# A fused attention and FP8 layer on eight cores: x taken in four lots, max units in pairs, Exp's table loaded ahead of V's copies

## The chip, the cores and the metric

The kernel runs on all 8 cores of one Trainium2 chip. Each core works alone on its share of the rows; nothing passes between cores. The time is device microseconds of the slowest core, from launch to end, so one late core sets it.

## The reference

For x of shape (2, 1024, 128) in float32, with 16 heads of 8:

```
xn    = layernorm(x)                                  # over the last axis, eps 1e-5
Q,K,V = xn @ WQ, xn @ WK, xn @ WV                     # 16 heads of 8
score = Q K^T / sqrt(8) + causal mask
attn  = softmax(score) V @ WO
dense = fp8(xn / s_in) @ fp8(kernel / s_k) * s_in*s_k + bias   # xn rounded to bf16 first
out   = x + attn + dense
```

The maximum of every score row is taken off before exp, and the causal mask is minus infinity above the diagonal.

## The kernel before, in words

**Share of a core.** Four cores share one batch. A core takes every fourth row as its 256 queries (`xq`, 2 tiles of 128 rows, QT = 2) and needs all 1024 rows as keys (`xk`, 8 tiles, KT = 8), so it normalises 10 tiles. Queries stand first in all tensors (tiles 0 and 1), keys behind them (tiles 2 to 9).

**Prologue.** x is loaded in three pieces (CHUNKS): 2 query tiles, 4 key tiles, 4 key tiles, from the queues of SyncE (SP) and ScalarE (ACT). VectorE (DVE) takes bn_stats (L523) and bn_aggr (L529) of a lot; ACT takes the square root (L424); DVE the reciprocal (L535) and the normalised tile (L286), one of the ten tiles being left to GpSimd (POOL_TILES). There are two lots: tiles 0 to 5 and tiles 6 to 9. TensorE (PE) transposes a piece (`turn_x`, L667), ACT copies it to `xnT` (L429), PE projects it (`project`, L677 to L681), and the result is copied to `qk` (L435, L437 on ACT; the second half of the first four key tiles on DVE, L558). While the first x travels, PE runs 14 matmuls on a zeroed tile (`WARM`, L657). DVE then cuts the queries of the first four heads into `q_first` (L554).

**Splitting into bf16 terms.** For the heads beyond the first four, q and k are split into three bf16 terms: ACT rounds (`cut_part`, L447), POOL subtracts (`take_rest` L385, `take_low` L389). DMAs spread the terms over partitions: `spread_queries` (L295) and `spread_keys` (L301), 12 and 6 transfers in all, issued by SP in one fixed order, some by ACT between its own operations. `kr` has two halves, k_loaded[0] and k_loaded[1]; the second half is needed from unit A(1,6) and from score step 1 on.

**Max units (A).** For each group of four heads g there are ten units A(g,i), i from 0 to 9: a unit fills one of the three PSUM banks of a ring (A_RING = 3, banks 4 to 6) with scores of a strip of 32 queries against up to 512 keys, four matmuls of 64 rows by 32 columns (L742), with the mask's matmuls behind them where the unit has a diagonal tile (L748), and DVE reduces the bank to a maximum (`take_max`, L573 and L577). A unit whose number is even takes the upper half of the array's rows for its first two matmuls and the lower for the others; an odd unit does the reverse (`half_of`, L729), so that two units in a row use different parts of the array. Group 0 works in float32 from `qk` and `q_first`, groups 1 to 3 in bf16 from `kr` and `qt`. A unit waits until the unit three places ahead of it in the ring is done with its bank (`wait_bank`, L705).

**The other operations of PE's order.** `T` turns the maxima into rows of the scores (L759, L767; bank of the ring; copied to `qz` by ACT for groups 0 to 2, L502, by DVE for group 3, L310). `S` is one of five steps of scores of a group (L805, mask L811), two PSUM slots; ACT takes exp of it (L492). `V` is one step of probabilities times values (L824), `O` the turn of a group's output (L783, L779), `D` the dense product (L835), `x`, `p`, `v` are the transposition and the projection of the last four key tiles and the two projections of V (L688), copied by ACT (L451). Score step 0 waits for `qz` of its group, step 1 for both copies of V. The whole order is one string (ORDER), which PE, ACT and DVE all follow:

```
ORDER = (
    "AAxAApAAAAAAvAAvATAAASAASASAAVSAVSAVAAVTAVAASASAAVSASAVAVATS"
    "AVSAASVAASSVVTOSOSVSDVVSSVVSVOVVO"
)
```

**ScalarE's tables.** Sqrt's table is loaded at the start (L418). Exp's is loaded at L476, behind `take_v(0)` and `take_v(1)` and ahead of the first `qz`.

**The factors of the dense part.** Three small DVE operations (L563 to L566) stand between the last normalised tile and the first `take_max`.

**The end.** After the last output step: transpositions of the attention's output, WO, the sum with x and dense, and the store.

Of the kernel before, what the change touches and what calls it, by code (L numbers as in the profile page):

```python
# [22 lines left out]
ALU = mybir.AluOpType  # L23
# [9 lines left out]
KT = S // 128  # L33
# [7 lines left out]
C = 512  # L41
# [32 lines left out]
    "AAxAApAAAAAAvAAvATAAASAASASAAVSAVSAVAAVTAVAASASAAVSASAVAVATS"  # L74
    "AVSAASVAASSVVTOSOSVSDVVSSVVSVOVVO"
# [74 lines left out]
def layer_kernel(nc, xk, xq, w_in, wf, s_in, s_k, bias, consts_in, bits_in, out):  # L150
    ctx = ExitStack()
    with ctx:
# [87 lines left out]
        half_projected = sem("half_projected")  # L240
# [3 lines left out]
        qk_half_ready = sem("qk_half_ready")  # L244
# [34 lines left out]
        def proj(n):  # L279
            return ps[:, ([Q_BANK] + K_BANKS)[n], 0:CHUNKS[n][1] * 128]  # L280

# [59 lines left out]
        def _(pool):  # L341
# [6 lines left out]
            pool.wait_ge(rstd_ready, 1)  # L348
# [62 lines left out]
        def _(act):  # L411
            load_x(act, 1, xk[0])
            for n in range(2):
                act.dma_start(w_sb[:, 2 * n:2 * n + 2, :], w_in[:, 2 * n:2 * n + 2, :]).then_inc(w_loaded[n], 16)
            act.dma_start(bits[:], bits_in).then_inc(bits_loaded, 16)
# [5 lines left out]
            def take_std(n):  # L421
                tiles = slice(LOTS[n].start, LOTS[n].stop)
# [3 lines left out]
            def take_xnT(n):  # L426
                first, tiles = CHUNKS[n]
                act.wait_ge(turned, n + 1)
                act.activation(xnT[:, first * 128:(first + tiles) * 128], ps[:, TURN_BANKS[n], 0:tiles * 128], ACT.Copy  # L429
                               ).then_inc(xnT_ready, 1)  # L430

            def take_qk(n):
                act.wait_ge(projected, n + 1)
                if n == 1:
                    act.activation(qk[:, CUTS[1]][:, 0:C // 2], proj(1)[:, 0:C // 2], ACT.Copy).then_inc(qk_ready, 1)  # L435
                else:
# [497 lines left out]
```

## Time and profile before

| what | value |
|---|---|
| median of 3 runs | 63.09 us (62.91 to 63.37) |
| the profiled execution, its own time | 62.89 us |
| its span on the slowest core (core 1), first to last instruction | 61.4 us |
| spans of the eight cores | 60.5 to 61.4 us |
| mean granted clock of the cores | 0.971 to 0.997 |

Times in the rows below are counted from the start of a core's span, in us, and are core 1's unless a group says otherwise. The 1.5 us between the execution's time and the span lie around the instructions.

### The profile page before, as it was taken

The page shows a single profiled execution, that of the slowest core. Times are in us where ns is not written, and L with a number is a line of the kernel's source. Part 1 is how long each engine was busy: PE and PEld are TensorE (multiplying, and loading weights), DVE is VectorE, ACT ScalarE, POOL GpSimd, SP SyncE. Part 2 cuts the span into 40 slices and gives each one's busy share as a digit, 9 for nine tenths or more (in the row PEclk, how much of TensorE's full clock was granted, in tenths as well). Part 3 has the DMA queues.
Part 4 walks back from the last instruction along what each step waited for, and adds up shares of the span by engine and source line. Part 5 has one row for each costly group of instructions (what it writes and reads, how often), then busy time and mean ns, then how long its engine had stood idle before and what let it go on. Part 6 is the DMA issues. An engine that isn't in the chain of part 4 may idle for free.

```text
span 61.4 us, 2566 instructions; the slowest of 8 cores (60.5 to 61.4 us)
## 1 busy us (share of the span) xinstructions
PE 52.5 (86%) x952; PEld 28.0 (46%) x952; DVE 39.2 (64%) x119; ACT 32.1 (52%) x50; POOL 28.6 (47%) x43
## 2 busy tenths in 40 slices
PE   0999678599998999939999999999999999994620
PEld 0333145232132787516544655635576667561410
DVE  2508596899709748876898888995497553024230
ACT  0090127644361403975975159763699489962300
POOL 4998040465517487777786888875000003000000
PEclk9999999999999999999999999999999999999998
DMA  0399611043872984000000000000000000000002
GB/s 0 77 281 153 184 27 28 0 106 84 244 208 61 276 204 116 5 11 0 0 11 0 5 11 0 0 11 0 0 11 0 0 5 11 0 0 11 0 0 85
DMA packets 4460, 3.41 MB, mean 56 GB/s; under 512 B 992, under 2 KB 4192, under 8 KB 4448
## 3 DMA queue, kind: packets, MB, share of 16 engines
q1 hardware_dynamic: 3008, 1.97, 13.3%
q10 hardware_dynamic: 1440, 1.28, 7.4%
q8 instruction: 8, 0.13, 0.9%
q14 instruction: 4, 0.03, 0.3%
HBM read 1.15 MB, written 0.13 MB: 21 GB/s over the span
## 4 chain that ended last, share of the span: by engine, by line
PE 70%; DVE 8%; issue 6%; DMA 6%; ACT 5%; DVEq 0%; ACTq 0%
PE ps L742 21%; PE ps L824 17%; PE ps L805 11%; DMA xs<-xq 6%; PE ps L688 4%; PE ps L748 3%; PE ps L667 2%; DVE stats L523 2%; PE ps L783 2%; PE ps L681 2%; PE ps L759 2%; DVE xn L286 2%; PE ps L811 2%; PE ps L867 1%; PE ps L767 1%
## 5 line engine op out<-in xcount | busy, mean ns | idle before, releaser
L577 DVE TENSOR_REDUCE half_max<-ps 128x1 f32<-128x512 f32 (+1 forms) x32 | 20.0, 652 | 5.5 <-PE ps L748 4.6
L492 ACT ACTIVATE probs<-ps 128x1024 f32<-128x1024 f32 (+1 forms) x20 | 17.9, 938 | 4.0 <-PE ps L811 3.8
L824 PE MATMUL ps<-probs,vr 128*32 128x224 f32 (+7 forms) x256 | 11.2, 292 | 0.0
L742 PE MATMUL ps<-kr,qt 64*32 64x512 bf16 (+3 forms) x144 | 9.2, 331 | 1.0 <-ACT qz L502 0.9
L742 PE MATMUL ps<-qk,q_first 64*32 64x512 f32 (+3 forms) x96 | 7.8, 490 | 1.0 <-DVE qk L558 0.7
L805 PE MATMUL ps<-qz,kr 64*128 64x256 bf16 (+7 forms) x128 | 7.5, 225 | 0.1
L657 PE MATMUL ps<-idle 128*128 128x512 bf16 x14 | 5.5, 579 | 1.6 <-DVE idle L512 1.6
L824 PEld LDWEIGHTS ps<-probs,vr 128*32 128x32 f32 x256 | 5.0, 109 | 3.0 <-issue 2.0
L748 PE MATMUL ps<-bits 64*32 64x128 bf16 x128 | 5.6, 216 | 0.0
L385 POOL TENSOR_TENSOR rest<-qk,parts 128x512 f32<-128x512 f32 (+1 forms) x3 | 3.0, 999 | 5.4 <-ACT parts L447 5.4
L805 PEld LDWEIGHTS ps<-qz,kr 64*128 64x128 bf16 x128 | 3.2, 94 | 4.4 <-issue 4.0
L573 DVE TENSOR_REDUCE half_max<-ps 128x2 f32<-128x256 f32 (+1 forms) x8 | 4.4, 556 | 1.2 <-PE ps L748 0.6
L407 POOL TENSOR_TENSOR dense_bias<-dense,bias_sb 128x256 bf16<-128x256 bf16 x1 | 0.7, 667 | 9.2 <-DVE dense L626 9.2
L742 PEld LDWEIGHTS ps<-kr,qt 64*32 64x32 bf16 x144 | 3.0, 89 | 4.3 <-issue 3.0
L811 PE MATMUL ps<-bits 64*128 64x64 bf16 x64 | 4.3, 189 | 0.0
L742 PEld LDWEIGHTS ps<-qk,q_first 64*32 64x32 f32 x96 | 2.2, 105 | 4.5 <-issue 4.4
L657 PEld LDWEIGHTS ps<-idle 128*128 128x128 bf16 x14 | 1.9, 138 | 4.8 <-issue 4.6
L389 POOL TENSOR_TENSOR parts<-rest,parts 128x512 bf16<-128x512 f32 (+1 forms) x3 | 3.0, 992 | 2.2 <-ACT parts L447 2.2
L344 POOL MEMSET kr<- 128x4096 f32 x1 | 3.5, 3511 | 0.4 <-POOLq L871 0.4
L748 PEld LDWEIGHTS ps<-bits 64*32 64x32 bf16 x128 | 3.3, 93 | 0.8 <-issue 0.6
L429 ACT ACTIVATE xnT<-ps 128x512 f32<-128x512 f32 (+1 forms) x3 | 1.6, 526 | 3.8 <-PE ps L667 3.8
L502 ACT ACTIVATE qz<-ps 128x512 bf16<-128x512 f32 x3 | 1.8, 591 | 3.4 <-PE ps L767 3.4
(89 smaller groups left out, 74.1 us busy)
## 6 DMA issues: line engine op xcount, KB each, us to landing
kr<-parts SPq DMA_DIRECT2D x8, 128.0 KB, 2.7
kr<-parts ACTq DMA_DIRECT2D x4, 128.0 KB, 3.0
xs<-xk ACTq DMA_DIRECT2D x1, 256.0 KB, 3.8
w_sb<-w_in ACTq DMA_DIRECT2D x2, 128.0 KB, 5.1
xs<-xk SPq DMA_DIRECT2D x1, 256.0 KB, 5.8
qt<-parts SPq DMA_DIRECT2D x4, 64.0 KB, 2.4
xs<-xq SPq DMA_DIRECT2D x1, 128.0 KB, 3.7
qt<-parts ACTq DMA_DIRECT2D x2, 64.0 KB, 2.7
```

The source lines that it names most:

```text
L344: pool.memset(kr[:].rearrange("p n a t -> p (n a t)").bitcast(fp32), BF16_ONES).then_inc(rows_set, 1)
L385: pool.tensor_tensor(rest[:, CUTS[n]], qk[:, CUTS[n]], parts[:, 0, CUTS[n]], ALU.subtract).then_inc(rest_ready, 1)
L389: pool.tensor_tensor(parts[:, 2, CUTS[n]], rest[:, CUTS[n]], parts[:, 1, CUTS[n]], ALU.subtract).then_inc(part_ready[2], 1)
L492: act.activation(probs[:, n % P_RING, :].rearrange("p (b c) -> p b c", b=2)[:, :, 0:used], ps_scores[:, n % S_RING, :, 0:used], ACT.Exp, s ...
L573: return dve.tensor_reduce(flat[:, ends[0]:ends[1] + 1:ends[1] - ends[0]], bank[:, 0:2 * 128 * pieces[0][3]].rearrange("p (u k) -> p u k", ...
L577: last = dve.tensor_reduce(flat[:, at:at + 1], bank[:, col:col + 128 * tiles], AX.X, ALU.max, negate=True)
L657: pe.matmul(ps[:, 7, :], idle[:, 0:128], idle[:], start=True, stop=True)
L742: last = pe.matmul(bank[STRIP * n:STRIP * (n + 1), col:col + tiles * 128], queries, keys, start=(m == 0), stop=not masked and m == len(pie ...
L748: last = pe.matmul(bank[STRIP * n:STRIP * (n + 1), col:col + 128], strip_eye[rows, 0:STRIP], mask[rows, :], start=False, stop=col == maske ...
L805: pe.matmul(banks[:, h, at:at + width(t)], tile_keys(2 * g + a, t)[rows], qz[rows, 2 * g + a, STRIP * t:SQ], start=(at == 0), stop=False, ...
L811: last = pe.matmul(banks[:, h, col:col + 2 * width(t)].rearrange("p (a q) -> p a q", a=2)[:, :, 0:STRIP], mask[rows, :], strip_eye[rows, 0 ...
L824: last = pe.matmul(ps_out[32 * j:32 * j + 32, STRIP * t:SQ], vr[:, t, VC * (J * g + j):VC * (J * g + j) + VW], probs[:, n % P_RING, at:at ...
```

## The change

x is taken in four lots: 2 query tiles, 2 key tiles, 2 key tiles, 4 key tiles. Each has a load, a semaphore, its own statistics, square root, reciprocal, normalisation, transposition, projection and copy. The loads are spread anew over the two queues: SP has x 0, x 1, WQ, x 3, the bit tables, then the small tensors; ACT has the constants, x 2, WK, then WV and WO. The tile left to POOL is tile 3 (it was tile 5). DVE's half copy of the first key piece (L558) and its matmul (L678) are gone; ACT copies all four projections. The banks of the prologue are given out anew. The 14 matmuls on the zeroed tile become 9. The factors go behind the max of A(0,3). Exp's table is loaded behind `cut_part(1, 2)`, ahead of `spread_keys(1, 1)` and of V's copies. ORDER has the A units in pairs almost everywhere.

```diff
-    "AAxAApAAAAAAvAAvATAAASAASASAAVSAVSAVAAVTAVAASASAAVSASAVAVATS"
-    "AVSAASVAASSVVTOSOSVSDVVSSVVSVOVVO"
+    "AAxAApAAAAAAvAAAvTAASAASAASAASVAAVVAASVTVAASAASAASVAAVSAAVST"
+    "VVAASAASAASVSVTDSVSVOVSSVOOSVSVVVO"
+FACTORS_AFTER = ("A", 0, 3)
-WARM = 14
+WARM = 9
+LOTS = [(0, QT), (QT, 2), (QT + 2, 2), (QT + KT // 2, KT // 2)]
 CHUNKS = [(0, QT), (QT, KT // 2), (QT + KT // 2, KT // 2)]
-LOTS = [range(0, QT + KT // 2), range(QT + KT // 2, NT)]
-POOL_TILES = [QT + 3]
+LOTS_OF = [1, 3, 4]
+POOL_TILES = [QT + 1]
...
-        TURN_BANKS = [0, 1, 2]
-        Q_BANK, K_BANKS, K_HALF_BANK, V_BANKS = 3, [0, 1], 6, [7, 3]
+        TURN_BANKS, PROJ_BANKS, V_BANKS = [0, 1, 2, 0], [3, 7, 1, 2], [7, 3]
...
             load_x(sp, 0, xq)
-            sp.dma_start(consts[:], consts_in).then_inc(consts_loaded, 16)
-            load_x(sp, 2, xk[1])
+            load_x(sp, 1, xk[0][:, 0:2, :])
+            sp.dma_start(w_sb[:, 0:1, :], w_in[:, 0:1, :]).then_inc(w_loaded[0], 16)
+            load_x(sp, 3, xk[1])
+            sp.dma_start(bits[:], bits_in).then_inc(bits_loaded, 16)
...
-            load_x(act, 1, xk[0])
-            for n in range(2):
-                act.dma_start(w_sb[:, 2 * n:2 * n + 2, :], w_in[:, 2 * n:2 * n + 2, :]).then_inc(w_loaded[n], 16)
-            act.dma_start(bits[:], bits_in).then_inc(bits_loaded, 16)
+            act.dma_start(consts[:], consts_in).then_inc(consts_loaded, 16)
+            load_x(act, 2, xk[0][:, 2:4, :])
+            act.dma_start(w_sb[:, 1:2, :], w_in[:, 1:2, :]).then_inc(w_loaded[1], 16)
+            act.dma_start(w_sb[:, 2:4, :], w_in[:, 2:4, :]).then_inc(w_loaded[2], 16)
...
             take_std(0)
+            take_std(1)
             take_xnT(0)
+            take_std(2)
+            take_qk(0)
             take_xnT(1)
-            take_qk(0)
-            take_std(1)
             cut_part(0, 0)
+            take_xnT(2)
             take_qk(1)
+            cut_part(1, 0)
+            take_qk(2)
+            take_std(3)
             cut_part(0, 1)
-            cut_part(1, 0)
             act.wait_ge(qt_zero, 1)
             spread_queries(act, 1)
-            take_xnT(2)
+            take_xnT(3)
             cut_part(1, 1)
-            take_qk(2)
+            take_qk(3)
             cut_part(0, 2)
             spread_keys(act, 0, 1, [0, 1])
             cut_part(1, 2)
+            act.activation(warm[:], eps[:], ACT.Exp).then_inc(table_loaded, 1)
             spread_keys(act, 1, 1)
             act.wait_ge(vr_set, 2)
             take_v(0)
             take_v(1)
-            act.activation(warm[:], eps[:], ACT.Exp).then_inc(table_loaded, 1)
...
-            take_stats(LOTS[0]).then_inc(stats_ready, 1)
+            take_stats(0)
             take_moments(0)
+            take_stats(1)
             take_rstd(0)
-            normalise(0, LOTS[0])
-            take_stats(LOTS[1]).then_inc(stats_ready, 1)
+            normalise(0)
             take_moments(1)
+            take_stats(2)
+            take_moments(2)
+            take_rstd(1)
+            normalise(1)
+            take_rstd(2)
+            normalise(2)
             dve.wait_ge(consts_loaded, 16)
             dve.wait_ge(qk_ready, 1)
             ...
-            take_rstd(1)
-            dve.wait_ge(half_projected, 1)
-            dve.tensor_copy(qk[:, CUTS[1]][:, C // 2:], ps[:, K_HALF_BANK, 0:C // 2]).then_inc(qk_half_ready, 1)
-            normalise(1, LOTS[1])
+            take_stats(3)
+            take_moments(3)
+            take_rstd(3)
+            normalise(3)
...
             turn_x(0)
+            project(0)
             turn_x(1)
-            project(0)
+            turn_x(2)
             project(1)
+            project(2)
             pe.wait_ge(bits_loaded, 16)
```

The waits follow: the first A unit needs three copies of `qk` (lots 0 to 2), units 6 to 9 of group 0 the fourth. The three operations of the factors are the same as before, called behind A(0,3)'s maximum.

## Rows read from the trace of the kernel before

**Rows 1.** The page: busy time of each engine
```profile
PE 52.5 (86%) x952; PEld 28.0 (46%) x952; DVE 39.2 (64%) x119; ACT 32.1 (52%) x50; POOL 28.6 (47%) x43
```

**Rows 2.** Busy time by stretch: window, length, PE, PEld, DVE, ACT, POOL, clock, DMA
```profile
27.40:46.50 19.10, 19.08 (x522) 10.83 (x526) 15.56 (x35) 12.95 (x17) 11.93 (x19) 1.00 0.02 4
```

**Rows 3.** The chain that ended last: start, length, what
```profile
6.18 0.52 DVE moments L529 x6
...
6.78 0.31 ACT std L424
...
10.31 0.67 PE ps L677 x2
...
11.52 0.44 DVE qk L558
...
28.58 0.41 PE ps L805 x8
...
32.45 0.33 PE ps L742 x4
...
33.35 0.34 PE ps L742 x8
...
45.53 0.11 PE ps L748 x8
```

**Rows 4.** Instructions of PE in order of time (start, length, line, idle before)
```profile
12.09 1.41 PE L742 MATMUL ps<-qk,q_first 64*32 64x512 f32 x16 [0.68 <-DVE qk L558]
...
14.02 2.17 PE L742 MATMUL ps<-qk,q_first 64*32 64x512 f32 x16
...
24.88 0.41 PE L759 MATMUL ps<-qt,bits 128*64 128x512 bf16 x2
25.10 0.44 PE L767 MATMUL ps<-bits,max_parts 128*64 128x64 bf16 x16
...
27.36 0.34 PE L742 MATMUL ps<-kr,qt 64*32 64x384 bf16 x4 [0.94 <-ACT qz L502]
...
47.44 0.41 PE L759 MATMUL ps<-qt,bits 128*64 128x512 bf16 x2
```

**Rows 5.** Instructions of DVE in order of time
```profile
4.82 1.26 DVE L523 BATCH_NORM_STATS2 stats<-xs 128x6 f32<-128x128 f32 x6 [2.20 <-DMA xs<-xq]
...
7.48 1.42 DVE L286 TENSOR_SCALAR xn<-xs,moments,rstd 128x128 f32<-128x128 f32 x5
...
12.89 0.15 DVE L563 RECIPROCAL inverse<-scales 128x2 f32<-128x2 f32 x1
...
13.99 1.92 DVE L577 TENSOR_REDUCE half_max<-ps 128x1 f32<-128x512 f32 x3
```

**Rows 6.** Instructions of ACT and its queue in order of time
```profile
10.18 0.38 ACT L437 ACTIVATE qk<-ps 128x256 f32<-128x256 f32 x1
...
20.79 1.18 ACTq L301 DMA_DIRECT2D kr<-parts  x2
...
24.61 0.60 ACT L451 ACTIVATE vr<-ps 128x512 f32<-128x512 f32 x1 [0.83 <-PE ps L688]
25.23 1.28 ACT L476 ACT_TABLE_LOAD   x1
...
26.64 0.58 ACT L502 ACTIVATE qz<-ps 128x512 bf16<-128x512 f32 x1
```

**Rows 7.** DMA issues: output, queue, count, size, median us to landing
```profile
kr<-parts ACTq DMA_DIRECT2D x4, 128.0 KB, 3.0
xs<-xk ACTq DMA_DIRECT2D x1, 256.0 KB, 3.8
```

**Rows 8.** The warm-up's matmuls on core 2 (duration min/median/max, first and last start)
```profile
L657 PE MATMUL ps<-idle x14: 379/452/634, 1.6 to 5.8; 128*128 128x512 bf16 x14
```

**Rows 9.** The same on core 4
```profile
L657 PE MATMUL ps<-idle x14: 380/631/631, 1.6 to 7.1; 128*128 128x512 bf16 x14
```

**Rows 10.** Instructions of POOL in order of time
```profile
7.58 0.84 POOL L286 TENSOR_SCALAR xn<-xs,moments,rstd 128x128 f32<-128x128 f32 x1 [1.66 <-DVE rstd L535]
```

More of the change, by code:

```diff
@@ L279, in proj, with lot @@
         def proj(n):
-            return ps[:, ([Q_BANK] + K_BANKS)[n], 0:CHUNKS[n][1] * 128]
+            return ps[:, PROJ_BANKS[n], 0:LOTS[n][1] * 128]
+        def lot(n):
+            return slice(128 * LOTS[n][0], 128 * sum(LOTS[n]))
         strip_eye, mask, ident = (bits[:, 64 * n:64 * (n + 1)].bitcast(bf16) for n in range(3))
@@ L288, in load_x @@
         def load_x(eng, n, src):
-            first, tiles = CHUNKS[n]
+            first, tiles = LOTS[n]
             eng.dma_start(xs[:, first:first + tiles, :], src).then_inc(x_loaded[n], 16)
@@ L421, in take_std @@
             def take_std(n):
-                tiles = slice(LOTS[n].start, LOTS[n].stop)
+                tiles = slice(LOTS[n][0], sum(LOTS[n]))
                 act.wait_ge(var_ready, n + 1)
@@ L426, in take_xnT @@
             def take_xnT(n):
[L427 removed]
                 act.wait_ge(turned, n + 1)
[L429 to L430 removed]
+                act.activation(xnT[:, lot(n)], ps[:, TURN_BANKS[n], 0:LOTS[n][1] * 128], ACT.Copy).then_inc(xnT_ready, 1)
             def take_qk(n):
                 act.wait_ge(projected, n + 1)
[L434 to L437 removed]
+                act.activation(qk[:, lot(n)], proj(n), ACT.Copy).then_inc(qk_ready, 1)
             def cut_part(p, n):
                 if p == 0:
[L442 to L444 removed]
+                    act.wait_ge(qk_ready, LOTS_OF[n])
                 else:
@@ L515, in _, with take_stats @@
             dve.memset(qt[:].rearrange("p a t -> p (a t)").bitcast(u32), 0).then_inc(qt_zero, 1)
-            def take_stats(tiles):
-                for t in tiles:
-                    for c, (first, _) in enumerate(CHUNKS):
-                        if t == first:
-                            dve.wait_ge(x_loaded[c], 16)
+            def take_stats(n):
+                dve.wait_ge(x_loaded[n], 16)
+                for t in range(LOTS[n][0], sum(LOTS[n])):
                     last = dve.bn_stats(stats[:, t, :], xs[:, t, :])
-                return last
+                last.then_inc(stats_ready, 1)
             def take_moments(n):
                 dve.wait_ge(stats_ready, n + 1)
-                for t in LOTS[n]:
+                for t in range(LOTS[n][0], sum(LOTS[n])):
                     last = dve.bn_aggr(moments[:, t, :], stats[:, t, :])
@@ L613, in _ @@
                     take_max(g, bank, A_BANKS[unit[2]]).then_inc(bank_free, 1)
+                    if unit == FACTORS_AFTER:
+                        take_factors()
                     if steps_left:
@@ L659, in turn_x @@
             def turn_x(n):
-                first, tiles = CHUNKS[n]
+                first, tiles = LOTS[n]
                 for i in range(tiles):
```

50 lines of the change are left out of this document (19 added, 31 removed).

## The prediction

> **What bounds the kernel now.** I read the page's busy times first: PE is busy 86% of the span, DVE 64%, ACT 52% [rows 1]. That average hides two stages, so the busy time by stretch came next: from 27.4 to 46.5 us PE is busy 19.08 of 19.10 us while DVE is busy 15.56 [rows 2]. There only less work on PE helps, until DVE's own 15.56 us bind. The chain of waits shows the other stage. Up to 12.09 us, the first max unit A(0,0), it goes from the first x, which ends DVE's wait at 4.82, through statistics, square root, transposition, copy, projection, and a last copy on DVE, one after the other [rows 3, 5]; from there it stays on PE but for one hole worth a step: PE idles 0.94 us before 27.36, waiting for `qz`, which ACT copies late because the table load stands in front of it [rows 4, 6]. The chain's end, from the last turn of maxima T3 at 47.44 on [rows 4], is the same 18 operations in both orders (six S, eight V, three O, D), so I take the end to move as T3 moves.
>
> **1. Four lots: the start of A(0,0).** Durations for two tiles come from the rows of six: bn_stats 1.26/6 = 0.21 each, bn_aggr 0.52 for six and so some 0.25 for two, normalising 1.42/5 = 0.28 a tile [rows 3, 5]. Waits between engines are the gaps of the chain: 6.70 to 6.78 from DVE to ACT, so 0.09, and 11.96 to 12.09 into PE, so 0.14 [rows 3, 4]; I use the latter for POOL too. Core 1, first x at 4.82: statistics 0 to 5.24, moments to 5.58, square root (0.31) to 5.97, meanwhile statistics 1, reciprocal to 6.2, two tiles normalised by 6.9. PE has them turned at 7.5, ACT copies by 7.85, PE projects lot 0 (0.67) by 8.65 and ACT copies it by 9.1. DVE goes on: moments 1, statistics 2 and moments 2 to 7.8, the reciprocal of lot 1 at 7.9. POOL's tile 3 takes 0.84, as tile 5 did [rows 10], and lands at 8.9; DVE has tiles 4 and 5 at 9.05. Turned at 9.33 and 9.5; ACT has xnT 1 at 9.8, then a cut, xnT 2 at 10.35; projections end at 10.6 and 11.1; copies of 256 columns take 0.38 and follow each other every 0.28 [rows 6], with `cut_part(1, 0)` between them: the third is done at 11.66. PE starts at 11.8: 0.3 us earlier. The five steps that now stand in ACT's queue ahead of the third copy eat most of what the halved lots save. Loads: the two key lots are second on their queues; the piece of 256 KB took 3.8 us [rows 7], so at 1.5 + 3.8 = 5.3 they are there when DVE wants them, at 5.5 and 7.0. If they share their bandwidth worse, A(0,0) is 0.4 later; if POOL's tile is quicker, 0.2 earlier.
>
> **2. The first scores.** A(0,0) and A(0,1) side by side took 1.41 and A(0,2) and A(0,3) 2.17 (to the next operation 1.34 and 2.11), because A(0,3) waited for A(0,0)'s reduction, which began only at 13.99, behind the factors that began at 12.89 [rows 4, 5]. Now x 3 is normalised by 13.3 (its square root stands behind the third copy), turned by 13.64, and A(0,0)'s reduction, free of the factors, runs from 13.25 to 13.95. That is still after A(0,2) has begun, so I keep 2.11 and gain 14.02 - 13.64 = 0.38; if the two ran side by side it would be 0.77 more. The factors fall where DVE waits for A(0,4), and cost nothing there. ACT's queue: its two query transfers (1.54) are issued about 0.6 earlier, so xnT 3 is ready before PE wants it. T0 comes at 24.45, 0.4 early.
>
> **3. Exp's table.** T0 takes 0.6 (24.88 to a little before 25.54 [rows 4]) and ends at 25.05; ACT, with V's copies (0.60 each) done by about 24.7, copies `qz` in 0.58, and PE goes on at 25.85 where it went on at 27.36: 1.5 early, of which 0.4 is carried and 1.1 the table's (the copy began 1.41 after the load did [rows 6], less 0.3 that T0 hid). The bound from below is nothing, if V's second copy is late instead. The load now lies ahead of `spread_keys(1, 1)`: two transfers issued at 20.79 and 21.36 move to about 21.9 and 22.4, land 3.0 later [rows 6, 7] at 25.4, and are first needed by A(1,6) at 26.25. Cover 0.8 us. V's copies are behind both and still meet PE's v at 22 to 24.
>
> The Trainium skill, ScalarE: Activation LUTs, What ACT_TABLE_LOAD costs, puts a drain of about 1.38 us on top of the 1.28 us. The row shows 1.28, and the copy of `qz` only 1.41 after the load's start [rows 6]. By the page the keys would land at 26.8 and A(1,6) would wait some 0.4 us.
>
> **4. Pairs.** A unit alone costs PE 0.33, two side by side 0.34 [rows 3]. Groups 1 to 3 had 20 runs of units making 21 slots; the new order has 15 runs and 16 slots, so 5 x 0.33 = 1.65. The chain's pieces of L742 and L748 from 27.36 to the one at 45.53 add up to 7.1 in 35 pieces, first and last of them in [rows 3, 4]; with the new pairs the same pieces make 5.7, since units with masks and 128 or 256 columns overlap less. I take 1.4. This is worth its full size only if both banks are free. A ring of three means that the second unit of a pair needs the unit two places ahead of the pair's first reduced, and a reduction takes 1.92/3, about 0.61 [rows 5]. Where only one S (0.41 and its mask's 0.06 [rows 3]) stands between pairs, PE comes round in some 0.87 and DVE needs 1.21. DVE has 19.10 - 15.56 = 3.5 us of idle time in this stretch to give up. PE's sum alone puts T3 at 47.44 - 1.5 - 1.4 = 44.5; DVE's work of some 19.4 us from 23.5 on (its 15.56 and the 3.8 of the units before and the last joins) puts it no earlier than 43. With 19.4 of 21 us of DVE needed, I give back 0.6 (four or five pairs out of fourteen split); ends 0 and 1.4.
>
> **5. The warm-up.** Fourteen matmuls on zeros: 631 ns each at first (0.43 from start to start), 379 later (0.22). Those are 1.2 and 2.4 GHz. On core 2 the 13 steps from the first start to the last take 4.2 us, so 6 or 7 of them were slow and the rise came near 4.4; on core 4 they take 5.5, so 12 or 13 and near 6.9; both after unbroken work from 1.6 [rows 8, 9]. Nine end at 1.6 + 9 x 0.43 = 5.5. A core that rises before that is untouched. One like core 4 has then stopped before its rise, waits 1.5 us for the first transposition, and may stay at 1.2 GHz. Up to A(0,0) that costs it 0.2 + 0.4 + 0.3 on the transposition, projection and their successors, some 0.9; if it also lasts through A(0,0) and A(0,1), 0.5 more. The slowest core counts; core 1 was 0.4 slower than the usual core for its late x, so a slow core of usual x adds 0.5 to 1.0, if there is one. I take 0.3, between nothing and 1.0.
>
> The Trainium skill, TensorE: Matmul & The Clock Gate, says that the low clock is the default and activity lifts it (What's actually happening), and that transpositions don't count as activity in the same way (Part 4: PE-mode transpose). No row here separates them; by that rule a missed rise lasts beyond the first transpositions, which is the third rival.
>
> **Sum.** 0.4 + 1.1 + 1.4 - 0.6 - 0.3 = 2.0. The profiled execution, 62.89 with a span of 61.4, would be 60.9; the median of the runs lies 0.2 higher, so 61.1.
>
> **Rivals.** Changes under 1% (0.6 us) can hardly be told from none.
> - *Pairs split.* DVE, and the late `qz`, leave the second bank taken in most pairs: only steps 1 and 3 remain, 1.5 - 0.3 = 1.2, or less with split pairs: 62.1. For it: DVE at 81% in the stretch. Against: the existing pairs at 33.35 and elsewhere did run side by side with the same ring.
> - *A(0,3) joins A(0,2)* and no core misses the rise: 0.4 + 0.7 + 1.1 + 1.4 - 0.5, so 3.1: 60.0. For it: A(0,0)'s bank is free 0.3 after A(0,2)'s start, not 0.7. Against: A(0,3) once began only when A(0,2) had drained.
> - *The low clock stays, and the kernel is slower.* One core of the eight misses the rise and stays at 1.2 GHz past A(0,3). The PE work from the first transposition to there is 1.1 (ten transpositions at 0.11) + 2.4 (projections, 0.67 for the first 256 columns [rows 3]) + 3.5 (four units [rows 4]) = 7.0 us at the high clock; double that, with two thirds on the path, is 4.6 us lost against 2.3 gained: 65.4. It decides from a missed rise of about 13.5 us on. Against: before, PE had holes like that of 0.68 ahead of 12.09 [rows 4] and did not fall back.
> - *Keys late:* the two transfers behind the load land late, at 26.2 if they take the 3.8 us of x and later if the load slips as well [rows 7]; A(1,6) and S step 1 then wait some 0.5: 61.6. For it: their cover shrinks from 3 us to 0.8. Against: only two transfers travel then.
> - The change may not do what it says where the table is concerned: a Copy could bring Sqrt's table back. Before, Copies behind L476 brought no load.
>
> **How the numbers follow.** Forecast, with its own range 60.4 to 61.9: 0.55. A(0,3) joined: 0.13. Pairs split: 0.16. Keys late: 0.05. A low clock into the first scores, ending near no change: 0.06; past them, slower: 0.05. Range 60.1 to 62.5: the joined case's 60.0 is at its lower end, pairs split inside, the low clock outside. Under 62.46 lie the first four but for a part of the split pairs: 0.84. Within 1%: 0.09. Slower: 0.07.
>
> **What would show it.** A(0,0) near 11.8 on the core that had 4.82; T0 near 24.4; one hole of about 0.5 instead of 0.94 after T0, and the table load near 20; pairs x8 in 0.34; DVE above 88% between T0 and T3; T3 near 45; the same 8.6 us from T3 to the last output step. 631 ns for all nine warm-up matmuls and long transpositions on a core would show a missed rise. T3 at 46.4 or later would prove step 4 wrong, A(0,0) after 12.1 step 1.

## The result and the profile after

The changed kernel takes 64.34 us (median of four executions, 63.86 to 64.58) where the kernel before takes 63.06 beside it; the ratio is 1.019, with an interval of 1.011 to 1.026. I had forecast 61.1 and a range of 60.1 to 62.5: it came out slower, by 1.1 to 2.6%, and outside the range. The profiled execution took 64.55 us with a span of 62.9. Medians below are over all executions of a kernel; the ratios leave out those that were disturbed, so the two need not agree, and one run has too few left for a ratio. In the diff quoted ahead of the prediction the second line of the new order has one A too many and two letters exchanged: it runs `VVAASASAASVSVTSDVSVOVSSVOOSVSVVVO`, with one unit alone between two steps of scores, and a step of scores ahead of D. The working's 15 runs of units in 16 slots are those of the true order, so no step hangs on it.

Where the time went is seen in marks that every core has. The table gives means over the eight cores of a profiled execution, in us: the start of A(0,0), the way from there to A(0,2), the first turn T0, the stretch from T0 to the fourth turn T3, and that from T3 to E, the last transposition of a group's output.

| kernel | A(0,0) | to A(0,2) | T0 | T0 to T3 | T3 to E | median | ratio [95%] |
|---|---|---|---|---|---|---|---|
| before | 11.65 | 1.93 | 24.45 | 22.55 | 8.59 | 63.06 | 1 |
| changed | 12.43 | 3.55 | 26.25 | 21.22 | 9.04 | 64.34 | 1.019 [1.011, 1.026] |

The middle gained 1.33 us. The part ahead of T0 lost 1.80, where my sum had it 0.1 earlier, and the end 0.45, where my sum had nothing. First the spans, by core:

```profile
core 1: 62.9 us, clock 0.988
core 2: 62.8 us, clock 0.890
core 3: 61.7 us, clock 0.924
...
core 7: 62.2 us, clock 0.896
```

Three cores have a mean clock below 0.93 (before: none below 0.97). Core 1, the slowest, shows 0.988 all the same: ahead of a core's first rise the profile holds no granted clock, and such time counts as full. The durations of its matmuls tell its clock instead. PE on core 1, in order of time (start, length, line, idle before it):

```profile
10.51 2.05 PE L681 MATMUL ps<-xnT,w_sb 128*128 128x256 f32 x4 [0.20 <-ACT xnT L434]
13.18 2.16 PE L743 MATMUL ps<-qk,q_first 64*32 64x512 f32 x16 [0.62 <-ACT qk L438]
15.29 0.47 PE L674 MATMUL ps<-consts,xn 128*128 128x128 f32 x1
15.91 0.96 PE L674 MATMUL ps<-consts,xn 128*128 128x128 f32 x3 [0.16 <-DVE xn L290]
16.80 1.50 PE L743 MATMUL ps<-qk,q_first 64*32 64x512 f32 x16
...
26.68 0.41 PE L760 MATMUL ps<-qt,bits 128*64 128x512 bf16 x2
...
48.51 0.41 PE L760 MATMUL ps<-qt,bits 128*64 128x512 bf16 x2
```

Against [rows 4]: the first pair of units takes 2.16 us where it took 1.41, and the second pair starts 3.62 behind the first, not 1.93. That second pair takes 1.50 where it took 2.17: A(0,3) now does run beside A(0,2).

**The clock.** The warm-up on core 1 and on core 2, and the granted clock of core 2 in two stretches (columns: window, length, PE, clock, DMA share, GB/s):

```profile
L664 PE MATMUL ps<-idle x9: 586/631/631, 1.6 to 5.0; 128*128 128x512 bf16 x9
...
L664 PE MATMUL ps<-idle x9: 380/634/634, 1.6 to 4.8; 128*128 128x512 bf16 x9
```

```profile
5.00:8.00 3.00, 1.56 (x6) 1.00 0.79 198
8.10:18.20 10.10, 9.12 (x44) 0.50 0.33 83
```

Against [rows 8, 9], two things happen. On core 1 all nine matmuls are at 1.2 GHz, and the clock stays low: the projection of lot 0 takes 1.19 and A(0,0) with A(0,1) 2.16. Core 2 does rise, its last idle matmul takes 380 ns (2.4 GHz) and the projection of lot 0 takes 0.67; but at 8.04 its granted clock falls back to half, and stays there to 18.28. Up to the fall PE was busy 1.56 of 3.00 us, with idle times of 0.69 and 0.62; in the kernel before it was busy 1.82 in the same stretch, and core 2 kept its clock.

Four cores fell back like core 2 (2, 3, 4 and 7, at 7.9 to 9.0 us), on three no rise came before A(0,0) had begun (1, 5 and 6), and core 0 rose at 10.9, just in time. On seven of the eight cores A(0,0) and A(0,1) took 1.71 to 2.17 together, where in the kernel with fourteen idle matmuls (e1 below) every core shows 1.29 and none falls back.

**DVE's held tiles.** DVE and POOL on core 1:

```profile
5.79 0.49 DVE L523 BATCH_NORM_STATS2 stats<-xs 128x6 f32<-128x128 f32 x2 [1.23 <-DMA xs<-xk]
...
13.32 0.18 DVE L535 RECIPROCAL rstd<-std 128x4 f32<-128x4 f32 x1 [1.40 <-ACT std L430]
13.84 2.44 DVE L290 TENSOR_SCALAR xn<-xs,moments,rstd 128x128 f32<-128x128 f32 x4 [0.34 <-DVE rstd L535]
```

```profile
13.90 1.15 POOL L391 TENSOR_TENSOR rest<-qk,parts 128x512 f32<-128x512 f32 x1 [2.41 <-ACT parts L446]
15.02 0.67 POOL L395 TENSOR_TENSOR parts<-rest,parts 128x256 bf16<-128x256 f32 x1
```

Four tiles took 2.44 us, where five took 1.42 before [rows 5]. Taken singly, the first of them takes 1.30 and ends 0.08 behind POOL's first operation, the second 0.71 and ends 0.08 behind POOL's second; the last two take 0.33 each. It is so on all eight cores. The kernel before had the same thing once, at a place where it cost little, and I had not looked at it:

```profile
13.16 0.85 DVE L565 TENSOR_SCALAR half_inverse<-inverse 128x2 f32<-128x2 f32 x1
```

```profile
12.81 1.17 POOL L385 TENSOR_TENSOR rest<-qk,parts 128x512 f32<-128x512 f32 x1 [0.93 <-ACT parts L447]
```

An operation on two columns that takes 0.85 and ends 0.03 after POOL's says the same. The Trainium skill, GPSIMD Engine Reference, Specifications, says that GpSimd's SBUF interfaces are shared with VectorE, with contention for DVE instructions in a two-port performance mode or with two SBUF inputs; the trace agrees that the two meet there, and shows the size: DVE waits until the end of POOL's operation of 1.15 us. Whether these operations of DVE run in such a mode, no row shows.

**The table.** ACT on core 1:

```profile
22.81 1.28 ACT L474 ACT_TABLE_LOAD   x1
22.87 1.17 ACTq L305 DMA_DIRECT2D kr<-parts  x2
24.10 0.20 ACT L474 ACTIVATE warm<-eps 128x1 f32<-128x1 f32 x1
...
26.71 0.60 ACT L450 ACTIVATE vr<-ps 128x512 f32<-128x512 f32 x1 [1.03 <-PE ps L688]
27.44 0.60 ACT L504 ACTIVATE qz<-ps 128x512 bf16<-128x512 f32 x1
```

No load stands ahead of `qz` now, and PE's idle 0.94 is gone. The keys' issues, which I had put behind the load, run beside it. The function behind the load starts 0.01 after it: this trace shows nothing of the drain of some 1.38 us that the Trainium skill, ScalarE: Activation LUTs, What ACT_TABLE_LOAD costs, puts on top.

**The middle.** Busy time of core 1 from T0 to T3, with the columns of [rows 2], and the page's group of max units on `kr`:

```profile
26.68:48.51 21.83, 20.85 (x574) 12.09 (x574) 18.41 (x44) 15.46 (x20) 14.23 (x23) 1.00 0.02 4
```

```profile
L743 PE MATMUL ps<-kr,qt 64*32 64x512 bf16 (+3 forms) x144 | 7.9, 330 | 0.1
```

The group had 9.2 us of busy time before: the pairs took off 1.3. DVE is busy 18.41 of 21.83 us, 84%.

### The profile page after: what moved, and what is told of

Its sections match the earlier page's. It is cut to its first block, busy times and chain, and to the rows that moved or that the text cites. A ratio compares the mean times of both kernels' runs of the same rounds, so it can differ in the third digit from the quotient of the medians.

```text
span 62.9 us, 2564 instructions; the slowest of 8 cores (61.0 to 62.9 us)
## 1 busy us (share of the span) xinstructions
PE 52.7 (84%) x947; PEld 28.4 (45%) x947; DVE 39.8 (63%) x120; ACT 33.4 (53%) x54; POOL 28.6 (45%) x43
## 3 DMA queue, kind: packets, MB, share of 16 engines
HBM read 1.15 MB, written 0.13 MB: 20 GB/s over the span
## 4 chain that ended last, share of the span: by engine, by line
PE 71%; issue 8%; DMA 7%; DVE 5%; ACT 3%; SPq 1%; DVEq 0%; ACTq 0%
PE ps L743 18%; PE ps L825 16%; PE ps L806 11%; PE ps L681 7%; DMA xs<-xk 7%; PE ps L688 3%; PE ps L749 3%; PE ps L674 3%; PE ps L760 2%; DVE xn L290 2%; PE ps L768 2%; PE ps L812 2%; PE ps L784 2%; PE ps L868 1%; ACT xnT L434 1%
## 5 line engine op out<-in xcount | busy, mean ns | idle before, releaser
L825 PE MATMUL ps<-probs,vr 128*32 128x256 f32 (+7 forms) x256 | 11.4, 293 | 0.1
L806 PE MATMUL ps<-qz,kr 64*128 64x256 bf16 (+7 forms) x128 | 8.1, 225 | 1.3 <-issue 0.8
L743 PE MATMUL ps<-kr,qt 64*32 64x512 bf16 (+3 forms) x144 | 7.9, 330 | 0.1
L664 PE MATMUL ps<-idle 128*128 128x512 bf16 x9 | 4.0, 626 | 1.6 <-DVE idle L514 1.6
L681 PE MATMUL ps<-xnT,w_sb 128*128 128x256 f32 (+1 forms) x8 | 4.4, 669 | 0.8 <-ACT xnT L434 0.8
L674 PE MATMUL ps<-consts,xn 128*128 128x128 f32 x10 | 3.2, 437 | 1.5 <-DVE xn L290 1.5
L290 DVE TENSOR_SCALAR xn<-xs,moments,rstd 128x128 f32<-128x128 f32 x9 | 4.0, 495 | 0.7 <-DVE rstd L535 0.3
L674 PEld LDWEIGHTS ps<-consts,xn 128*128 128x128 f32 x10 | 2.0, 200 | 4.8 <-issue 4.5
L523 DVE BATCH_NORM_STATS2 stats<-xs 128x6 f32<-128x128 f32 x10 | 2.3, 280 | 2.3 <-DMA xs<-xk 1.2
```

Of the source, the lines that this page charges most:

```text
L290: return eng.tensor_scalar(xn[:, t, :], xs[:, t, :], moments[:, t, 0:1], rstd[:, t:t + 1], ALU.subtract, ALU.mult)
L664: pe.matmul(ps[:, 7, :], idle[:, 0:128], idle[:], start=True, stop=True)
L674: last = pe.transpose(ps[:, TURN_BANKS[n], i * 128:(i + 1) * 128], xn[:, first + i, :], const("eye"))
L681: pe.matmul(proj(n), w_sb[:, min(n, 1), :], xnT[:, lot(n)], start=True, stop=True).then_inc(projected, 1)
L743: last = pe.matmul(bank[STRIP * n:STRIP * (n + 1), col:col + tiles * 128], queries, keys, start=(m == 0), stop=not masked and m == len(pie ...
L806: pe.matmul(banks[:, h, at:at + width(t)], tile_keys(2 * g + a, t)[rows], qz[rows, 2 * g + a, STRIP * t:SQ], start=(at == 0), stop=False, ...
```

## The experiments

Each diff is against the changed kernel unless it says otherwise. The marks are means over the eight cores, as above.

| run | A(0,0) | to A(0,2) | T0 | T0 to T3 | T3 to E | median | ratio [95%] |
|---|---|---|---|---|---|---|---|
| e1, warm-up of 14 | 11.54 | 3.48 | 25.06 | 21.10 | 8.98 | 63.19 | 0.995 [0.991, 1.000] |
| e2, early square root | 12.35 | 2.54 | 24.87 | 21.18 | 9.06 | 63.67 | 1.000 [0.993, 1.007] |
| e3, old order | 12.36 | 3.55 | 26.07 | 21.75 | 9.10 | 65.31 | none |
| e4, before, warm-up of 9 | 12.85 | 2.61 | 25.98 | 23.14 | 8.68 | 66.52 | 1.041 [1.027, 1.055] |
| e5, before, new order | 11.77 | 1.93 | 24.57 | 22.84 | 8.70 | 63.58 | 1.011 [1.005, 1.017] |
| e6, e1 and e2 together | 12.30 | 1.98 | 24.26 | 21.18 | 8.98 | 61.91 | 0.983 [0.980, 0.987] |
| e7, e6 and 8 memsets | 12.19 | 1.98 | 24.04 | 21.16 | 8.97 | 61.92 | 0.978 [0.973, 0.983] |
| e8, before, early table | 11.68 | 1.93 | 24.53 | 21.82 | 8.62 | 62.47 | 0.988 [0.983, 0.993] |
| e9, e6, late table | 12.32 | 1.98 | 24.32 | 22.59 | 8.97 | 63.84 | 1.010 [1.006, 1.014] |
| e10, e1, POOL waits | 11.43 | 2.16 | 23.61 | 21.15 | 8.98 | 61.38 | 0.971 [0.967, 0.975] |
| e11, e6, 3 fewer on DVE | 12.13 | 1.98 | 24.17 | 21.30 | 8.69 | 61.99 | 0.975 [0.970, 0.981] |
| e12, e11, keys first | 11.53 | 3.38 | 24.94 | 21.06 | 8.66 | 62.47 | 0.988 [0.985, 0.992] |
| e13, e10, 3 fewer | 11.71 | 2.16 | 23.91 | 21.12 | 8.62 | 61.21 | 0.970 [0.966, 0.973] |
| e14, e13, warm-up of 9 | 11.59 | 2.28 | 23.82 | 21.02 | 8.80 | 62.56 | 0.987 [0.982, 0.992] |

**e1: the warm-up at fourteen again.**

```
-WARM = 9
+WARM = 14
```

> The changed kernel with 14 matmuls on zeros again instead of 9, nothing else. Clock theory (the low clock through the prologue is most of the loss): the rise comes before 7.5 us on all cores, the projections of lots 0 to 2 take 0.45 each from start to start instead of 0.85, A(0,0) starts 0.7 to 1.3 us earlier than in the changed kernel, and the time falls from 64.3 to about 63.2. Collision theory (DVE's normalisation of the last four tiles stands behind POOL's subtractions): those four tiles still take 2.4 us, and A(0,2) gains only what A(0,0) gains; by it alone the clock is worth 0.3 and the time is 64.0.

63.19, 1.15 below the changed kernel (1.5 by the ratios), and A(0,0) 0.89 earlier, as the clock theory had it. The clock is one loss, and not the whole. The way from A(0,0) to A(0,2) keeps its 3.48.

**e2: the square root of x(3) behind the second copy of Q and K.**

```
             take_qk(1)
+            take_std(3)
             cut_part(1, 0)
             take_qk(2)
-            take_std(3)
             cut_part(0, 1)
```

> The changed kernel with the square root of the last lot moved ahead of cut_part(1, 0) and the third copy of qk on ACT; the warm-up stays at 9. Collision theory: the last four tiles are normalised before POOL begins rest(1), in 1.1 us instead of 2.4; their transpositions no longer wait, and A(0,2) starts 0.4 to 1.5 us earlier, more where the clock is high: about 63.5. Clock theory: PE at the low clock ends A(0,1) no earlier, so little is won: 64.1.

63.67. DVE's tiles now lie ahead of POOL's operation. Where the clock was up, A(0,2) came 1.81 behind A(0,0) (three cores); where it was low, 3.14 (four; the eighth shows 2.34): the gain is seen whole only where the other loss is absent.

**e3: the order of before in the changed kernel.**

```
-    "AAxAApAAAAAAvAAAvTAASAASAASAASVAAVVAASVTVAASAASAASVAAVSAAVST"
+    "AAxAApAAAAAAvAAvATAAASAASASAAVSAVSAVAAVTAVAASASAAVSASAVAVATS"
...
```

> The changed kernel with the order string of before. If pairs are worth what the prediction took (1.4 less 0.6) and nothing is lost behind T3, the time is 65.1. By the two traces, T0 to T3 became 1.2 shorter (part of it the table's) and the stretch behind T3 0.5 longer: then the order as a whole is worth 0.2 to 0.5, and the time is 64.5 to 64.8, with the stretch behind T3 shorter by 0.5 than in the changed kernel.

65.31, with a lowest of 64.08: too wide a spread to choose between the 64.5 to 64.8 and the 65.1 expected. The marks are clearer. The stretch from T0 to T3 is 0.53 longer than in the changed kernel. The end stays long: the order is not what lengthened it.

**e4: the kernel before with nine idle matmuls.**

```
-WARM = 14
+WARM = 9
```

> The kernel before with 9 matmuls on zeros instead of 14, nothing else. Clock theory: cores that rose after 5.5 us now miss the rise, their projections and first scores run at 1.2 GHz, and the slowest core is 0.8 to 1.5 us later: 63.9 to 64.5. If the missed rise belongs to the four lots (more and shorter PE work) and not to the shorter warm-up: 63.1, no change.

66.52, 4% slower: this one line costs the kernel before 2.6 us by the ratio, more than the 0.8 to 1.5 expected. The loss belongs to the shorter warm-up, not to the four lots. Core 0, the slowest, on PE:

```profile
13.73 2.30 PE L742 MATMUL ps<-qk,q_first 64*32 64x512 f32 x16 [0.68 <-DVE qk L558]
```

Four cores show 2.30 there and four 1.43, where all showed 1.41 [rows 4]. In the means T0 is 1.53 later; that the stretch behind it grew by 0.59 as well, no run explains.

**e5: the kernel before with the new order alone**, and **e8: with the early table alone** (there the load moves from behind `take_v(1)` to ahead of `spread_keys(act, 1, 1)`, as in the change).

> The kernel before with the changed order of the steps alone (V's products in pairs, scores that follow each other). Theory A (the pairs shorten the stretch between the first and the fourth turn, and nothing of it hangs on the table): the stretch falls from 22.55 to 21.8 to 22.0, the stretch behind the fourth turn stays at 8.6, the time is 62.3 to 62.6. Rival B (without the early table the scores that follow each other wait for exponentials that start late, and the order gains nothing): the stretch stays at 22.3 to 22.6, the time at 62.9 to 63.3.

> The kernel before with the load of Exp's table moved alone, from behind V's copies to ahead of the last copies of key rows. Theory A (the load of 1.28 stood between V's copies and the first copy of the queries, and PE waited 0.94 for that copy; ahead, it lies beside the landing of the keys): the stretch from the first to the fourth turn falls by 0.8 to 0.9 to 21.7, the time to 62.2. Rival B (the load delays the issue of the key rows' copies, and the first scores wait for them by as much as the load took): the stretch stays at 22.4 to 22.6, the time at 63.0 or above.

Both theories on e5 missed: they had the stretch shorter or unchanged. e5 is 1.1% slower and its stretch 0.29 longer; the piece from T1 to T2 grew from 7.38 to 8.10 and PE waits there, as in this row of core 1 ("issue" is idle time that no record ends, so what it waits for stays open):

```profile
39.68 0.57 PE L824 MATMUL ps<-probs,vr 128*32 128x224 f32 x4 [0.35 <-issue]
```

e8 is 1.2% faster, its stretch 0.73 shorter. PE and ACT on core 1:

```profile
25.66 0.34 PE L742 MATMUL ps<-kr,qt 64*32 64x384 bf16 x4
```

```profile
20.20 1.28 ACT L471 ACT_TABLE_LOAD   x1
...
24.92 0.60 ACT L502 ACTIVATE qz<-ps 128x512 bf16<-128x512 f32 x1 [0.33 <-PE ps L767]
```

The unit that waited 0.94 in [rows 4] follows at once, 1.50 behind T0 (24.16) instead of 2.48. The two parts depend on each other: with the table early, the new order shortens the stretch by 0.72 (21.82 to 21.10 in e1, which has the four lots too), without it the order costs.

**e6: e1 and e2 together.**

> The changed kernel with the two losses taken out at once: fourteen idle matmuls instead of nine, and the square root of x(3) in ACT's queue right behind the second copy of Q and K, so that DVE's last normalisation is over before POOL works on rest(1). Theory A (two independent losses: the granted clock ahead of the first scores, 1.15 by the run with fourteen, and DVE's tiles held by POOL's operations, 1.3 to 1.7 by the warm cores of the run with the early square root): A(0,2) starts 1.8 behind A(0,0) on all eight cores, the first turn at 23.0 to 23.8, the profiled run at 61.2, the median at 61.6, faster than before by 2 to 3%. Rival B (the early turn of x(3) only moves the wait to the first scores' rows or to the keys): the first turn stays above 24.2 and the time at 62.6 to 63.2.

61.91, faster than before by 1.7%, 0.3 above what Theory A had. A(0,2) follows A(0,0) after 1.8 on seven cores, so the two losses do add. But T0 lies at 24.26, above the 23.8 expected, since A(0,0) came 0.76 later than in e1. ACT on core 3 shows why:

```profile
10.11 0.38 ACT L438 ACTIVATE qk<-ps 128x256 f32<-128x256 f32 x1 [0.33 <-PE ps L681]
10.71 0.30 ACT L430 ACTIVATE std<-moments,eps 128x4 f32<-128x4 f32 x1 [0.21 <-DVE moments L529]
...
11.21 0.36 ACT L438 ACTIVATE qk<-ps 128x256 f32<-128x256 f32 x1
```

The third copy, for which A(0,0) waits, now stands behind a square root that waits for DVE. The eighth core, core 1, takes 3.14 from A(0,0) to A(0,2): its clock, up since 5.3, fell back at 12.13, although the warm-up is the long one.

```profile
12.40 2.16 PE L743 MATMUL ps<-qk,q_first 64*32 64x512 f32 x16 [1.02 <-ACT qk L438]
```

```profile
8.00:12.10 4.10, 2.59 (x10) 1.00 0.15 32
12.20:15.50 3.30, 3.10 (x20) 0.50 0.52 129
```

PE idles 1.02 to 1.43 ahead of A(0,0) in e6, and so in e7, e9 and e11; in each of the four, one core of eight falls back at 11.2 to 12.1. In e1, e10, e12 and e13, with the long warm-up too, PE idles 0.63 to 0.66 there, and none of 32 cores falls back.

**e7: eight memsets of one column on DVE, in e6.** The end of 9.0 us is left. In all kernels so far with ends of 9.0, `qz` of group 3 on DVE starts 0.46 behind the increment that it waits for, and 0.09 behind it in the kernel before.

```
             dve.memset(qt[:].rearrange("p a t -> p (a t)").bitcast(u32), 0).then_inc(qt_zero, 1)
+            for n in range(8):
+                dve.memset(pad[:, n:n + 1], 0.0)
```

> The same kernel with eight memsets of one column on DVE right behind its first four, before x is there, where DVE has nothing to do. In the changed kernel and in all of its variants the fourth copy of the queries on DVE starts 0.46 after the increment of the semaphore that it waits for, on every core, and in the kernel before 0.09 after it; the stretch from the fourth turn to the last transposition is 9.0 to 9.1 in the one and 8.58 in the other, whatever the order of the steps. Theory A (the delay belongs to the place of the instruction in DVE's stream, so it moves when eight instructions stand ahead of it): the copy starts 0.1 behind the semaphore, the stretch is 8.6, and the time 0.3 to 0.4 below the kernel without them. Rival B (it belongs to what is done there: data, banks, the state of PE): the copy stays at 0.46, the stretch at 9.0, and the time is equal or 0.1 higher.

Half of A came true. DVE's rows on core 1: before, changed, and e7:

```profile
48.28 0.69 DVE L310 CAST qz<-ps 128x512 bf16<-128x512 f32 x1 [0.69 <-PE ps L767]
```

```profile
49.75 0.69 DVE L314 CAST qz<-ps 128x512 bf16<-128x512 f32 x1 [1.06 <-PE ps L836]
```

```profile
45.12 0.17 DVE L594 TENSOR_TENSOR neg_max<-half_max 128x8 f32<-128x8 f32 x1 [0.54 <-DVE half_max L581]
...
46.77 0.69 DVE L315 CAST qz<-ps 128x512 bf16<-128x512 f32 x1 [0.69 <-PE ps L771]
```

The idle time ahead of the copy fell from 1.06 to 0.69, but ahead of the joined maxima it rose to 0.54, where it is 0.17 in the kernel without memsets; and the turn waits for those. Counted through DVE's stream, its waits on semaphores included, the late instruction is the 188th in both, as in every kernel so far, on all eight cores: 0.37 late at the copy (0.46 less 0.09) and at the maxima (0.54 less 0.17), and in the kernel before at the reciprocal of a group's sums, with 0.22 of idle time ahead of it, where PE waited for nothing. (The row of the changed kernel names PE's L836 as the releaser; the increment of L768 had come 0.46 earlier.)

**e11: three instructions fewer on DVE, in e6.**

```
-                dve.wait_ge(max_zero, 1)
+                if g == 0:
+                    dve.wait_ge(max_zero, 1)
```

> The kernel with fourteen idle matmuls and the early square root, and DVE waits for the cleared rows of the maxima once instead of four times, which takes three instructions out of its stream; all else is the same. In every kernel so far the 188th instruction of DVE, and no other, started 0.22 to 0.41 late on all eight cores, whichever it was: the fourth copy of the queries in the changed kernel and its variants, the joining of the last maxima where eight memsets stood ahead, the reciprocal of a group's sums in the kernel before. Theory A (the delay sits at that place of the stream): the copy starts 0.09 behind its semaphore, the 188th is now an instruction of the group's division, where PE waits for nothing; the stretch behind the fourth turn is 8.55 to 8.65 in place of 8.97 and the time 61.4 to 61.6. Rival B (any instruction of that stretch can be the late one): the stretch stays at 8.9 to 9.0 and the time at 61.9.

The copy starts 0.09 behind its increment again, and the stretch behind T3 is 8.69 (8.60 to 8.77 on seven cores, 8.93 on one). Theory A holds for the mechanism; which operation is late in its place can't be seen, since the 188th is now a wait that lasts over 1 us anyway. The ratio goes from 0.983 to 0.975; the median, 61.99, doesn't show it.

**e10: POOL's `rest(1)` behind DVE's last tile, in e1.**

```
             take_rest(0)
+            pool.wait_ge(xn_ready, NT - len(POOL_TILES))
             take_rest(1)
```

> The changed kernel with fourteen idle matmuls, and one wait more: POOL starts rest(1) only when DVE has normalised all its tiles of x(3). ACT's order is that of the changed kernel. Theory A (DVE's first tile of x(3) takes 1.30 in place of 0.28 because POOL's TENSOR_TENSOR of rest(1) runs beside it, and the second 0.71 because of low(0)): the four tiles take 1.1 together, A(0,2) starts 2.1 to 2.4 behind A(0,0) instead of 3.48, the first turn is 1.0 to 1.3 earlier than in the run with fourteen (24.4 to 25.5), the time falls from 63.2 to 62.0 to 62.4. Rival B (the tile is slow for a reason of its own, a wait for rstd or for the square root on ACT): the tiles keep 2.4 and everything behind POOL comes 1.2 later: 63.2 to 64.4.

61.38, better than the 62.0 to 62.4 expected, and below e1 by 1.8 in the median, 1.5 by the ratios and 1.45 at T0. Core 3 of e1 and of e10, DVE's tiles and PE, and in e10 POOL:

```profile
12.34 2.43 DVE L290 TENSOR_SCALAR xn<-xs,moments,rstd 128x128 f32<-128x128 f32 x4 [0.33 <-DVE rstd L535]
```

```profile
11.67 1.29 PE L743 MATMUL ps<-qk,q_first 64*32 64x512 f32 x16 [0.66 <-ACT qk L438]
13.78 0.30 PE L674 MATMUL ps<-consts,xn 128*128 128x128 f32 x1 [0.81 <-DVE xn L290]
14.40 0.81 PE L674 MATMUL ps<-consts,xn 128*128 128x128 f32 x3 [0.33 <-DVE xn L290]
```

```profile
11.55 1.12 DVE L290 TENSOR_SCALAR xn<-xs,moments,rstd 128x128 f32<-128x128 f32 x4 [0.34 <-DVE rstd L536]
```

```profile
12.87 1.15 POOL L391 TENSOR_TENSOR rest<-qk,parts 128x512 f32<-128x512 f32 x1 [2.91 <-DVE xn L290]
```

```profile
10.89 1.29 PE L744 MATMUL ps<-qk,q_first 64*32 64x512 f32 x16 [0.65 <-ACT qk L439]
12.12 1.00 PE L675 MATMUL ps<-consts,xn 128*128 128x128 f32 x4
```

The only edit is a wait on POOL, and DVE's four tiles fall from 2.43 to 1.12. PE's two waits of 0.81 and 0.33 are gone. Making one engine wait made the kernel 2.5% faster.

**e12: the third copy first, in e11.**

```
             take_qk(1)
+            take_qk(2)
             take_std(3)
             cut_part(1, 0)
-            take_qk(2)
             cut_part(0, 1)
```

> As the run with three waits fewer, and in ACT's queue the third copy of Q and K stands right behind the second, then the square root of x(3), then the copies of parts: the keys of the first scores no longer wait behind the square root. Theory A (in the kernel with the early square root A(0,0) came 0.7 later, at 11.7 to 12.8, since the third copy stood behind the square root, which waits for DVE's moments): A(0,0) starts at 11.0 to 12.0, A(0,2) 1.9 to 2.2 behind it, DVE's tiles still end ahead of rest(1); the time is 0.4 to 0.7 below the run with three fewer: 60.8 to 61.1. Rival B (the square root comes later by the copy, the tiles meet POOL again): A(0,2) starts 3 behind A(0,0), and the time is that of the run with three fewer, or above it.

Theory A missed, B holds. A(0,0) came at 11.53 as wanted, but with it came `cut_part(0, 1)` and POOL's operation; the tiles took 2.33 on core 1, the third of them now being held, and A(0,2) came 3.38 behind. An order of ACT's queue only happens to keep DVE and POOL apart; the wait of e10 does.

**e9: the late table, in e6.**

> The kernel with fourteen idle matmuls and the early square root, with Exp's table loaded behind V's copies as in the kernel before. Alone in the kernel before, the early load shortened the first to the fourth turn by 0.85 (22.55 to 21.7), and the pairs alone lengthened it by 0.3. Theory A (the order of the steps needs the early table: with a late one the scores that follow each other wait for exponentials): the stretch from the first to the fourth turn grows from 20.95 to 22.5 to 22.9, the time to 63.3 to 63.9. Rival B (the two are independent): the stretch grows by 0.85 to 21.8 and the time to 62.8.

Theory A: 63.84, the stretch 1.41 longer than in e6, about twice the 0.73 of e8. PE on core 1:

```profile
26.70 0.40 PE L806 MATMUL ps<-qz,kr 64*128 64x256 bf16 x4 [1.23 <-ACT qz L504]
```

The first step of scores waits for `qz`, by 1.11 to 1.58 on the eight cores, where the hole was 0.90 to 1.03 in the kernel before. The new order puts two units between T0 and that step, the old one three, so a late `qz` costs more in it. The exponentials of Theory A have a smaller part: on two cores a later step of scores waits 0.68 for them. On core 3 the granted clock fell back to half behind the hole, from 27.5 to 30.9.

**e13: all three losses out** (e10 with e11's edit), and **e14: the same with nine idle matmuls.**

> The changed kernel with the three losses taken out: fourteen idle matmuls, POOL's rest(1) behind DVE's last tile, and DVE's wait for the cleared rows once instead of four times. Theory A (three losses that add: 1.15, 1.8 and 0.35): A(0,0) at 10.9 to 12.0, A(0,2) 2.2 behind it, first to fourth turn 21.0 to 21.1, 8.6 behind it, the median 60.9 to 61.1, 3.2 to 3.5% below the kernel before. Rival B (with the keys' parts as late as they are now, a shorter end brings nothing, or the 188th instruction now costs elsewhere): 61.3 to 61.5.

> As the run with all three, with nine idle matmuls again: the part of the change that shortens the warm-up, in a kernel in which nothing else is lost. Theory A (the clock's loss stands in its own right: cores whose clock is low during the projections and the first scores start the first turn later): it costs 1.0 to 1.5, the time is 62.0 to 62.5, and part of the cores show first scores of 2.16 in place of 1.29. Rival B (the clock cost only because PE stood idle at the collision, so that it rose late; without that idle time it rises early enough): it costs less than 0.4, 61.0 to 61.4.

e13 takes 61.21, between the 60.9 to 61.1 of Theory A and the 61.3 of Rival B, and 3.0% less than before: with e10 it is the fastest kernel here, and it has all of the change but the short warm-up. The end's 0.36 is seen in the marks (8.98 to 8.62), but between e10 and e13 the median falls by 0.17 and the ratio hardly at all, since A(0,0) happened to come 0.28 later; whether the whole 0.36 reaches the time is not settled. e14 takes 62.56, so Theory A holds: the short warm-up costs 1.35 by the medians, 1.1 by the ratios, with PE's wait for the tiles gone. The means of the marks don't show it; its T0 is 23.06 to 24.89, e13's 23.11 to 24.47. Three cores fell back at 8.3 to 9.4, two of them have a slow first pair, the spans are 57.9 to 60.4, and the time is that of the last. On three of its cores the end takes 8.96 to 8.98 though the copy of `qz` isn't late (as on one core of e11 and of e12): PE loses 0.33 at a step of products there, and no run shows why.

## Why the prediction was wrong

- *What bounds the kernel*: right. The middle is PE's; e8 and e5 change it as the chain said.
- *Step 1, A(0,0) 0.3 earlier.* With the clock up (e1, e10, e13) its mean lies between 0.2 earlier and 0.1 later than before, although the first statistics start 0.7 earlier than before (3.62 to 3.71 against 4.37). I had the second piece of x there when DVE wanted it; DVE waited 1.23 for it on core 1. The cost in ACT's queue was foreseen.
- *Step 2, x(3).* This is the step that failed. "Now x 3 is normalised by 13.3" took 0.28 a tile from five tiles that ran while POOL did nothing beside them. In the new order the tiles meet `rest(1)` and `low(0)`, the four take 2.44, and the transposition of x(3) waits. Undone, it gives 1.5 us (e10). The rival that A(0,3) joins A(0,2) came true: the pair takes 1.50 to 1.64 in place of 2.17 on six cores of the changed kernel, and 1.64 on all of e10; the gain was drowned by its late start.
- *Step 3, the table: 1.1.* The mechanism was right, the size too large: 0.73 in the middle and 0.76 in the time (e8, by the ratio). In the old order PE's hole was 0.94, and I had counted from the row behind the hole to where I put that row, beyond what the hole could give. The keys were not late, so that rival falls. (By the landing at 26.8 that the prediction worked out beside it, the wait would have been 0.55, not 0.4; there was none.)
- *Step 4, pairs: 1.4 less 0.6.* Measured 0.72 with the early table (e8 to e1), 0.53 in e3, so the term was about right, and PE's busy time fell by 1.3 of the 1.4. DVE is at 84% there, below the 88% I had put. What I missed is that it needs step 3: alone it costs 0.29 (e5), and without step 3 in e9 the loss is 1.41, most of it a longer wait for `qz`. Table and order together gave 1.45 where I had 1.9.
- *The end, "the same 8.6 us".* Wrong by 0.4, for a cause outside my list: one late instruction of DVE (e7, e11). The 18 equal operations on PE said nothing of DVE's.
- *Step 5, warm-up: 0.3, between nothing and 1.0.* Mis-sized, and its rule was wrong: 1.2 (e1, at T0 and in the median), 1.1 to 1.35 (e14), 2.6 in the kernel before (e4). "A core that rises before that is untouched" failed: four cores rose between 4.5 and 5.6 and fell back at 7.9 to 9.0, and on three more no rise came before A(0,0) had begun. Against a fall I had put one hole of 0.68 that did no harm. My rival had one core of eight, at a chance of 0.05; it was seven, and the clock was up again by the end of the second pair on five of them, which is why it cost 1.2 and not 4.6.

Put together in the table's means, I had T0 0.1 earlier (0.4 less 0.3), the stretch 1.9 shorter and the end as it was: 2.0 less. Measured are 1.80 later, 1.33 shorter and 0.45 longer: 0.92 more, 2.9 away from the forecast. At T0 the held tiles cost 1.45 (e1 against e10) and the clock 1.2 (the changed kernel against e1); with both out, T0 is 0.84 earlier than before, 0.4 more than I had given the lots. The time rose by 1.28 and not by 0.92, since it goes by the slowest core and not by the mean: the longest span lay 0.45 above the mean of the eight before, and 0.95 above it now.

## What to carry to other kernels

Before an operation of DVE is moved, look at what POOL does at its new time: a duration taken from a stretch with an idle POOL is not its duration beside a POOL operation, and a row that is far too long for its size is the sign. Idle matmuls that raise the clock are judged by the slowest core and by what follows them, not by the core that rises first: a core that has risen can fall back in the holes behind them; and when a constant delay stays through every reordering, count instructions before looking for a dependence.

## What had not been expected of the hardware

- DVE's TENSOR_SCALAR on SBUF waits for the end of a TENSOR_TENSOR of POOL: 1.30 and 0.71 in place of 0.34, in every kernel where the two met (1.18 and 0.71 in e12). It goes the other way too: in e6 `rest(1)` starts within DVE's last tile and takes 1.31 in place of 1.15. Not all of DVE is held: in the changed kernel four BATCH_NORM_STATS2 (10.58 to 11.45) ran beside POOL's `rest(0)` (10.82 to 11.49) at 0.22 each, where [rows 5] have 0.21.
- The 188th instruction of DVE's stream is late, by 0.37 at the end of a stage, whatever it is, in every kernel here of the old length or longer; with three instructions fewer (e11 to e14) none is seen late, the 188th being a long wait there. That it goes by place and not by operation is shown by e7 and e11; what happens at that place no run shows.
- The granted clock can fall back within the prologue: on four cores of the changed kernel at 7.9 to 9.0, on none in the kernel before; and at 11.2 to 12.1 on one core each of e6, e7, e9 and e11.
- Issues of DMAs from ACT's queue go on beside a table load (22.87 beside 22.81).
